# Gate logits of attention 0 on VectorE, side work of attentions 2 and 3 in pieces of a slot, and three of four heads masked by GpSimd

## The diff under test

In attention 0 the router logits of a batch were made by TensorE: two transposes of the new state, a copy by ScalarE, matmuls with the gate, a copy by ScalarE. Now VectorE multiplies the new state with the gate's rows, laid out on all partitions, four experts of one tile at a time, and sums each product; one such operation stands in each of eight slots. In attentions 2 and 3 VectorE's row maxima stand first in each slot, and the joining of rows, the statistics, the normalisation, the writes of the state by ScalarE and their neighbours are cut into pieces that stand in slots of their own, with several offsets moved by two to four slots. In attention 3 GpSimd selects in three of four heads, where it was one of two.

```diff
@@ -59,8 +59,8 @@
...
-    F_AT, LG_AT = W_AT + 4, W_AT + 5
-    FIRST, LAST = X_AT, (NB - 1) * U + LG_AT + 1
+    G_AT = W_AT + 1
+    FIRST, LAST = X_AT, (NB - 1) * U + G_AT + 4 * TB
@@ -86,7 +86,7 @@
...
-        newT = sb("newT", [P, SEQ])
+        gates, gated = sb("gates", [P, E, P]), sb("gated", [P, E // 2, P])
@@ -107,7 +107,7 @@
...
-                      (onward["gate"][:], onward["gate_in"])]
+                      (gates[:].rearrange("p e c -> p (e c)"), w["gate_row"].partition_broadcast(P))]
@@ -234,9 +234,6 @@
...
-                        if (b := at(q, F_AT)) is not None:
-                            pe.wait_ge(onward_ready, b + 1)
-                            return
@@ -290,7 +287,6 @@
...
-                    after(pe, lg_out, before(LG_AT, n + LAG_PV))
@@ -299,19 +295,6 @@
...
                     i.then_inc(weighed, 1)
-
-                def turn_new(b):
-                    pe.wait_ge(x_done, TB * (b + 1))
-                    for t in range(TB):
-                        i = nc.tensor.transpose(psM[:, 0, t * P:(t + 1) * P], x_state[:, TB * b + t, :], consts["ident"][:])
-                    i.then_inc(onward_psum, 1)
-
-                def logits(b, slot):
-                    pe.wait_ge(onward_ready, b + 1)
-                    pe.wait_ge(o_ready, min(SLOTS, slot - LAG_PV))
-                    for t in range(TB):
-                        i = nc.tensor.matmul(psO[:, 1, t * E:(t + 1) * E], newT[:, t * P:(t + 1) * P], onward["gate"][:], start=True, stop=True)
@@ -332,16 +315,11 @@
...
-                    if (b := at(slot, F_AT)) is not None:
-                        bank_free(slot, False)
-                        turn_new(b)
...
-                    if (b := at(slot, LG_AT)) is not None:
-                        logits(b, slot)
@@ -383,29 +361,15 @@
...
-                def take_new(b):
-                    act.wait_ge(onward_psum, b + 1)
-                    after(act, lg_psum, b)
-                    nc.scalar.activation(newT[:], psM[:, 0, :], ACT.Copy).then_inc(onward_ready, 1)
-
-                def take_logits(b, slot):
-                    act.wait_ge(lg_psum, b + 1)
-                    after(act, weighed, min(SLOTS, slot - LAG_PV))
-                    nc.scalar.activation(onward["logit"][:, TB * b:TB * (b + 1), :], psO[:, 1, 0:TB * E].rearrange("p (t e) -> p t e", e=E), ACT.Copy).then_inc(lg_out, 1)
...
-                    if (b := at(slot, LG_AT + 1)) is not None:
-                        take_logits(b, slot)
...
-                    if (b := at(slot, F_AT)) is not None:
-                        take_new(b)
@@ -476,6 +440,19 @@
...
+                def gate_x(b, q):
+                    t, some = q // 2, slice(E // 2 * (q % 2), E // 2 * (q % 2 + 1))
+                    if b == 0 and q == 0:
+                        dve.wait_ge(in_rest, IN_REST)
+                    dve.wait_ge(x_done, TB * b + t + 1)
+                    after(dve, lg_out, 2 * TB * b + q)
+                    nc.vector.tensor_tensor(gated[:], x_state[:, TB * b + t, :].unsqueeze(1).to_broadcast([P, E // 2, P]), gates[:, some, :], ALU.mult).then_inc(gate_done, 1)
+
+                def sum_logits(b, q):
+                    t, some = q // 2, slice(E // 2 * (q % 2), E // 2 * (q % 2 + 1))
+                    dve.wait_ge(gate_done, 2 * TB * b + q + 1)
+                    nc.vector.tensor_reduce(onward["logit"][:, TB * b + t, some], gated[:], AX.X, ALU.add).then_inc(lg_out, 1)
@@ -495,6 +472,11 @@
...
+                    for q in range(2 * TB):
+                        if (b := at(slot, G_AT + 2 * q)) is not None:
+                            gate_x(b, q)
+                        if (b := at(slot, G_AT + 2 * q + 1)) is not None:
+                            sum_logits(b, q)
@@ -512,11 +494,12 @@
...
     ON_AT, Y_AT = OT_AT + 6, OT_AT + 9
-    F_AT = Y_AT + (20 if causal else 11)
+    F_AT = Y_AT + (22 if causal else 11)
     LG_AT = F_AT + 2
     SLOTS = NB * H
-    GET_AT, NORM_AT = X_AT - 35, X_AT - 15
-    JOIN_AT, STATS_AT = (X_AT - 18, X_AT - 17) if last["K"] else (X_AT - 21, X_AT - 17)
+    SPLIT_AT = QK_AT + 5
+    GET_AT, NORM_AT = X_AT - 37, X_AT - 12
+    JOIN_AT, STATS_AT = (X_AT - 16, X_AT - 14) if last["K"] else (X_AT - 21, X_AT - 14)
     FIRST, LAST = GET_AT, SLOTS - H + LG_AT + 3
     B0 = P if causal else SEQ
@@ -599,11 +582,11 @@
...
         def by_select(n):
 
-            return n % 2 == 0
+            return n % 4 != 3
 
         def selects(n):
 
-            return (n + 1) // 2
+            return n - n // 4
@@ -731,9 +714,9 @@
...
                     for step in range(4):
-                        if (b := at(s, QK_AT + 3 + step)) is not None:
+                        if (b := at(s, SPLIT_AT + step)) is not None:
                             split_qk(b, step)
-                    if (b := at(s, Y_AT + 4)) is not None:
+                    if (b := at(s, Y_AT + 6)) is not None:
                         root_var(b)
@@ -917,11 +900,11 @@
...
-                def take_qk(b):
-                    act.wait_ge(qk_psum, b + 1)
-                    after(act, split, 4 * (b - 1))
-                    for j in range(2):
-                        nc.scalar.activation(qk[:, b % 2, j * SEQ:(j + 1) * SEQ], psX[:, j, :], ACT.Identity, bias=bqk[:, j:j + 1]).then_inc(qk_ready, 1)
+                def take_qk(b, j):
+                    if j == 0:
+                        act.wait_ge(qk_psum, b + 1)
+                        after(act, split, 4 * (b - 1))
+                    nc.scalar.activation(qk[:, b % 2, j * SEQ:(j + 1) * SEQ], psX[:, j, :], ACT.Identity, bias=bqk[:, j:j + 1]).then_inc(qk_ready, 1)
@@ -954,33 +937,35 @@
...
-                def write_last(b):
-                    act.wait_ge(l_rooted, 4 * b + 4)
-                    for tile in range(TB):
-                        nc.scalar.activation(x_state[:, TB * b + tile, :], ly(b)[:, tile, :], ACT.Identity, bias=lshift[:, b % 2, tile:tile + 1],
-                                             scale=lrstd[:, b % 2, tile:tile + 1]).then_inc(x_ready, 1)
-
-                def write_x(b):
-                    act.wait_ge(rooted, 4 * b + 4)
-                    for t in range(TB):
-                        nc.scalar.activation(x_state[:, TB * b + t, :], y[:, t, :], ACT.Identity, bias=shift[:, t:t + 1], scale=rstd[:, t:t + 1]).then_inc(x_done, 1)
+                def write_last(b, tile):
+                    if tile == 0:
+                        act.wait_ge(l_rooted, 4 * b + 4)
+                    nc.scalar.activation(x_state[:, TB * b + tile, :], ly(b)[:, tile, :], ACT.Identity, bias=lshift[:, b % 2, tile:tile + 1],
+                                         scale=lrstd[:, b % 2, tile:tile + 1]).then_inc(x_ready, 1)
+
+                def write_x(b, t):
+                    if t == 0:
+                        act.wait_ge(rooted, 4 * b + 4)
+                    nc.scalar.activation(x_state[:, TB * b + t, :], y[:, t, :], ACT.Identity, bias=shift[:, t:t + 1], scale=rstd[:, t:t + 1]).then_inc(x_done, 1)
...
-                    if (b := at(s, NORM_AT + 4)) is not None:
-                        write_last(b)
-                    if (b := at(s, Y_AT + 9)) is not None:
-                        write_x(b)
+                    for t in range(TB):
+                        if (b := at(s, NORM_AT + 4 + t)) is not None:
+                            write_last(b, t)
+                        if (b := at(s, Y_AT + (12 if causal else 9) + t)) is not None:
+                            write_x(b, t)
...
-                        take_qk(b)
-                    if (b := at(s, V_AT + 2)) is not None:
+                        take_qk(b, 0)
+                        take_qk(b, 1)
+                    if (b := at(s, V_AT + 4)) is not None:
@@ -1011,41 +996,46 @@
...
-                def normalise(b):
...
+                def normalise(b, t):
+                    o = (psA, psB)[t][:].rearrange("p g (j c) -> p (g j) c", c=32)
+                    dve.wait_ge(ot_psum, TB * b + t + 1)
+                    if t == 0:
+                        after(dve, on_psum, b)
+                    nc.vector.reciprocal(rinv[:, t, :], o[:, :, HD]).then_inc(inverted, 1)
+                    dve.wait_ge(inverted, TB * b + t + 1)
+                    nc.vector.tensor_tensor(On[:, t, :].rearrange("p (h c) -> p h c", h=H), o[:, :, 0:HD],
+                                            rinv[:, t, :].unsqueeze(2).to_broadcast([P, H, HD]), ALU.mult).then_inc(normed, 1)
...
+                def add_y(b):
                     dve.wait_ge(y_psum, b + 1)
                     dve.wait_ge(xb_ready, b + 1)
                     after(dve, x_done, TB * b)
                     nc.vector.tensor_tensor(y[:], psB[:, 0:TB, :], xb[:, b % 2], ALU.add).then_inc(y_steps, 1)
+
+                def norm_stats(b):
                     dve.wait_ge(y_steps, 5 * b + 1)
                     for t in range(TB):
                         nc.vector.bn_stats(stats[:, t, :], y[:, t, :]).then_inc(y_steps, 1)
+
+                def norm_moments(b):
```

(44 more changed lines are left out.)

## What the kernel has to compute

```python
def _L0_attn_ref(x, ...):                      # H, HD = 16, 64
    Q, K, V = projections of x, reshaped to heads
    scores = jnp.einsum('bnhd,bmhd->bhnm', Q, K)
    scores = scores * (SCALE * adaptive_scale)[None, :, None, None] / TEMP
    w = jax.nn.softmax(scores, axis=-1)
    attn = jnp.einsum('bhnm,bmhd->bnhd', w, V).reshape(B, N, H * HD)
    y = x + (attn @ Wo.T + bo)
    return (y - mu) / jnp.sqrt(var + EPS) * gamma + beta

def _L0_ffn_ref(inputs, gate_w, ...):          # 8 experts, top 1
    logits = jnp.einsum('td,ed->te', tokens.astype(jnp.float32), gate_w)
    ...

def _L3_attn_ref(hidden_states, ...):          # N_HEAD, D = 16, 8; _L2_attn_ref is alike, without the mask
    w = jnp.einsum('bhnd,bhmd->bhnm', q, k) * jax.lax.rsqrt(float(D))
    mask = jnp.tril(jnp.ones((S, S), dtype=jnp.float32))
    w = jnp.where(mask > 0, w, NEG)
    w = jax.nn.softmax(w, axis=-1)
    attn = jnp.einsum('bhnm,bhmd->bhnd', w, v)
    ...

# x is (16, 256, 128), float32
x = _layernorm(x + _L0_attn_ref(x, ...))       # then the same with L0_ffn, L1_attn, L1_ffn,
...                                            # L2_attn, L2_ffn, L3_attn
x = _layernorm(x + _L3_ffn_ref(x, ...))
```

## Where the time went without the edit

| | before |
|---|---|
| median of 3 runs | 2918.98 us (2911.59 to 2920.91) |
| profiled execution | 2925.58 us, of which the span is 2923.9 us |
| TensorE busy, share of the span | 79% |
| VectorE, ScalarE, GpSimd busy | 50%, 50%, 47% |
| mean granted TensorE clock | 0.893 of full speed |

### One profiled run, no edit

How to read it: one execution, slowest core, us unless ns; L and a number is a source line. 1 busy time by engine, 2 the same in 40 slices (tenths; PEclk the granted TensorE clock), 3 DMA queues, 4 the chain that set the end, 5 groups by cost and what they waited for, 6 DMA issues and landing times. The chain is left out here.

```text
span 2923.9 us, 52306 instructions
## 1 busy us (share of the span) xinstructions
PE 2323.7 (79%) x17722; PEld 1627.0 (56%) x17722; DVE 1450.9 (50%) x4042; ACT 1472.9 (50%) x3688; POOL 1377.3 (47%) x2196
## 2 busy tenths in 40 slices
PE   6999999995466999981399589996996999736860
PEld 4666666663464666650399545553553677425740
DVE  3555555554015999983133266772003666421743
ACT  4666666663245999980022146774221666512421
POOL 2444444443317888734533465631003676362255
PEclk9999999998685999995699788998997999867975
DMA  3000000002113222203111143320002333110212
GB/s 137 1 1 1 1 1 1 1 1 71 58 51 97 74 74 74 70 1 114 49 49 48 55 123 87 99 71 8 0 0 73 105 94 90 34 48 27 87 58 62
DMA packets 100387, 153.41 MB, mean 52 GB/s; under 512 B 16850, under 2 KB 69988, under 8 KB 93092
## 3 DMA queue, kind: packets, MB, share of 16 engines
q1 hardware_dynamic: 88356, 128.32, 14.2%
q0 software_dynamic: 11776, 21.81, 2.5%
HBM read 99.85 MB, written 48.24 MB: 51 GB/s over the span
## 5 line engine op out<-in xcount | busy, mean ns | idle before, releaser
L181 POOL TENSOR_SCALAR A_prob<-A_prob,A_rinv 128x256 f32<-128x256 f32 x512 | 235.4, 478 | 372.7 <-DVE A_rinv L433 372.7
L1008 DVE TENSOR_REDUCE A_nmax<-A_S 128x2 f32<-128x512 f32 (+1 forms) x512 | 309.1, 621 | 184.0 <-PE A_S L787 87.2
L939 ACT ACTIVATE A_PT<-A_E 128x512 f32<-128x512 f32 (+1 forms) x512 | 273.1, 547 | 149.5 <-PE A_E L810 66.1
L428 DVE TENSOR_REDUCE A_nmax<-A_S 128x2 f32<-128x512 f32 x256 | 164.8, 685 | 161.2 <-PE A_S L271 161.2
L371 ACT ACTIVATE A_prob<-A_S,A_nmax 128x256 f32<-128x256 f32 x512 | 234.8, 477 | 4.9 <-DVE A_nmax L428 4.9
L1825 POOL COPY L_wr<-L_w 128x1024 f32 (+1 forms) x144 | 104.3, 726 | 246.9 <-PE L_k L1899 124.7
L1818 POOL DMA_INDIRECT sent<-x_state,row x160 | 154.6, 966 | 118.8 <-DVEq L2074 71.0
L1590 DVE TENSOR_SCALAR_CACHE_REDUCE A_D<-A_S 128x256 f32<-128x256 f32 x512 | 193.4, 416 | 17.2 <-PE A_S L1373 12.6
L1596 DVE COPY A_PT<-A_T 128x512 f32<-128x512 f32 x256 | 174.8, 685 | 19.3 <-PE A_T L1386 18.9
L1386 PE MATMUL A_T<-ident_sb,A_D 128*128 128x128 f32 x1024 | 161.3, 281 | 27.2 <-ACT A_D L1515 14.6
L1992 ACT ACTIVATE L_silus<-L_k 128x512 f32<-128x512 f32 x72 | 43.0, 597 | 261.8 <-PE L_k L1895 261.8
(11 more groups left out here) (383 smaller groups left out, 5984.4 us busy)
## 6 DMA issues: line engine op xcount, KB each, us to landing
A_QS<-stack_q SPq DMA_DIRECT2D x144, 192.0 KB
A_KS<-stack_k SPq DMA_DIRECT2D x144, 192.0 KB
L_xe<-sent SPq DMA_DIRECT2D x46, 256.0 KB
results<-L_ye SPq DMA_DIRECT2D x46, 256.0 KB
stack_q<-A_parts SPq DMA_DIRECT2D x48, 192.0 KB
stack_k<-A_parts SPq DMA_DIRECT2D x48, 192.0 KB
L_w<-f_w SPq DMA_DIRECT2D x24, 256.0 KB, 10.3
sent<-A_zeros SPq DMA_DIRECT2D x9, 512.0 KB
```

What stands on the lines that cost most here:

```text
L181: nc.gpsimd.tensor_scalar(prob[:, n % NP, j, t, :], prob[:, n % NP, j, t, :], rinv[:, n % NP, j, t:t + 1], 1.0, ALU.mult, ALU.mult).then_i ...
L428: nc.vector.tensor_reduce(nmax[:, n % NP, j, :], psS[n % 2][j][:], AX.X, ALU.max, negate=True).then_inc(maxed, 1)
L939: nc.scalar.activation(PT[:, n % RING, :], psE[n % 2][:, 0:BLOCKS, :].rearrange("p a b -> p (a b)"), ACT.Exp, scale=scale).then_inc(expd, 1)
L1008: nc.vector.tensor_reduce(nmax[:, b % 2, :, h], view, AX.X, ALU.max, negate=True).then_inc(maxed, 1)
```

## On the chip

Change in run time: -0.46%.

| | before | after |
|---|---|---|
| median of 19 runs each | 2916.11 us (2907.97 to 2929.26) | 2906.47 us (2896.25 to 2918.16) |
| ratio | | 0.9954, 95% interval 0.994 to 0.9967 |
| profiled execution, its span | 2925.58 us, 2923.9 us | 2913.36 us, 2911.6 us |
| TensorE, VectorE, ScalarE, GpSimd busy | 79, 50, 50, 47% | 79, 52, 50, 49% |
| mean granted TensorE clock | 0.893 | 0.885 |

A forecast was written before the change was run, and what follows sets the result against it. TensorE was taken to bound attentions 0, 2 and 3, in attention 2 with waits for VectorE's row maxima. Savings of 12 + 8 + 11 = 31 us, a few lost to GpSimd's bursts, gave 2890 us, range 2872 to 2914.

The forecast's parts named there:

- Attention 0, forecast at 12 us net: Attention 0: TensorE loses the router's transposes and logit matmuls, VectorE's 88 us of added operations mostly hide; net 12 us saved.
- 14 us for 96 matmul instructions: Attention 0: two transposes and four logit matmul instructions a batch go, priced at 98.03 us for 655 instructions.
- 4.7 us for a wait that disappears: Attention 0: the projections no longer wait for the turned state, saving 4.7 us.
- 3 us at the end: End of attention 0: the last batch's eight VectorE operations run alone, about 3 us more than the transposed way.
- 4 us at the start: Kernel start: ScalarE waits for a 512 KB gate row load in place of 4 KB, about 4 us at 100 GB/s.
- Attention 2, forecast at 8 us: Attention 2: row maxima ahead of side work cut into one-slot pieces save half of TensorE's wait, 8 us.
- Attention 3, forecast at 11 us: Attention 3: 128 mask matmuls go, at 0.083 us of TensorE's time each, saving 11 us.
- GpSimd keeps up: Attention 3: GpSimd, 71% busy, gets 64 more selections of 409 ns, 26 us, and should just keep up.
- The strongest way to the other side: Attention 0: VectorE's extra operations delay row maxima and copies; if half of 88 us reaches TensorE, time ends near 2932 us.

## Afterwards

### Why the prediction was right in attention 0, and wrong in attention 2 and in a size

The whole change was forecast to save 29 us and saved 13.4 us (9.6 to 17.5). The time, 2906.47 us, lay inside the range given, but the gain was less than half the forecast: one of its three terms came to nothing and one was twice too large. The larger part of the gain comes from attention 0, where TensorE no longer makes the router's logits: 11.5 us in the profile, and 7.6 us (3 to 12) when that change was timed alone. The rest comes from attention 3, 5 us in the profile and 6 us (2 to 10) timed alone.

- **Attention 0, forecast at 12 us net: right in kind and in its sum, with two terms off that cancel.** The forecast was 14 us for 96 matmul instructions and 4.7 us for a wait that disappears, less 3 us at the end and 4 us at the start. Measured in the profiles: the loop fell from 662.6 to 645.0 us (17.6), the end got 4.1 us longer, the larger gate load cost 1.3 us, the last write of the state came 0.6 us later after the last weighing. The 4 us were too much because the 100 GB/s they were worked out with is a mean over the first 100 us; over the first 30 us the kernel before moved 251 GB/s. VectorE's added operations, 64 of 774 ns and 64 of 672 ns or 92.5 us in all, hid in the loop: VectorE is busy 70 us of 100, and TensorE 98.89.
- **Attention 2, forecast at 8 us: this step failed.** It said that TensorE waits for row maxima because of the order of VectorE's work, so that putting row maxima first, and cutting the side work into pieces behind them, would save half of that wait. The order does make a wait: with the indexed gathers replaced by plain loads from another queue, the new order brings a steady batch from 18.2 to 16.6 us and attention 2 from 286.0 to 262.2 us. But in the batches in which GpSimd gathers rows, TensorE's signals reach VectorE and ScalarE late in either order, by 1.7 to 2.4 us in the old one and 2.4 to 2.9 us in the new one. In the kernel after TensorE then waits some 1.6 us, and the granted clock falls in the stretch after it (0.83 over 10 us). From the fifth on such a batch takes 19.9 to 20.5 us in the kernel after, where a batch without gathers takes 16.6 us. In five profiles with gathers attention 2 took 293.3, 291.5 and 297.2 us in the old order, and 298.3 and 287.5 us in the new one: 294.0 and 292.9 us in the mean. The gain of the new order was lost in the batches with gathers. GpSimd's time isn't what does it: with memsets of 951 ns in the gathers' place attention 2 took 262.8 us.
- **Attention 3, forecast at 11 us: right in kind, half in size.** The term that was mis-sized is the 0.083 us for each of 128 mask matmuls, the mean of all instructions of that stretch, among them float32 ones and those of 256 columns. With GpSimd's larger share of the selections alone, steady batches fell from 17.35 to 16.87 us with eight mask matmuls less, 0.060 us each, and two instructions of that kind start 0.06 us after one another in the trace. All of attention 3 fell from 263.7 to 258.6 us, less than 128 times 0.060 us, as its first three batches saved nothing. The Trainium skill, page TensorE: Matmul & The Clock Gate, section Back-to-back issue gap, has about 81 ns for a sustained pair of weight load and matmul of 128 columns and about 56 ns for a matmul by itself. The 0.06 us measured here are near the second, though each of these matmuls has a weight load of its own; the measurement decides.
- **GpSimd keeps up: right.** It is busy 80 us of 100 in attention 3, and between 2270 and 2480 us TensorE has no wait for its selections.
- **The strongest way to the other side,** VectorE's added work holding TensorE up in attention 0 until the kernel is slower, did not come: between 100 and 680 us TensorE waits 0.4 us for VectorE.

By the profiles, what held is 11.5 + 5 us and about nothing for attention 2, 16.5 us, inside the timed interval of the whole change.

What is not settled: why the signals come late. The replaced loads differ from the gathers in two things, the queue that issues them and the indices; they were not tried one by one. The traces speak for late signals and not for late matmuls: in the batch shown, the updates of a turned score, of eight weighing matmuls and of two transposes behind it come at 1792.09, 1792.19 and 1792.23 us, much closer together than the 0.64 us that the weighing takes by its record. But the ends of matmuls are modelled, and no experiment separates the two. Nor is it shown why the clock fell in some executions and not in others, or whether the new order makes that likelier; two profiles of it are too few.

### What to carry to other kernels

When a wait names an engine, look at whether that engine started late itself, and at what it waited for: here VectorE was named, but once a batch it idled 2.67 us for a matmul that had ended by its record, while gathers were being issued. A batch with gathers and one without, in the same trace, hint at what the gathers cost before anything is rearranged (803 against 884 matmul instructions in 100 us in the kernel before). Price an instruction that goes by its own kind, from the starts of two in a row, not by the mean of the stretch: the mean was 0.083 us, the price 0.060 us.

### What the runs showed of the hardware that was not expected

- While GpSimd issues four gathers of 128 rows each, updates of TensorE's semaphores come late in each steady batch, the latest by 1.7 to 2.9 us; with plain loads from SyncE's queue none is over 0.05 us late. Taking the gathers out of one attention of the kernel after shortened the profiled span by 45.6 us (2911.6 to 2866.0 us), of which 36 us lie between the first and the last score of that attention.
- After the wait of 1.68 us in the kernel after, the granted clock fell, and so it did once a batch, six times in a row, 20 us apart. It fell in both orders, and not in every execution: over 100 us in the batches with gathers the mean clock was 0.97, 1.00 and 0.90 in the three profiles with the old order and 0.92 and 0.91 in the two with the new, and 1.00 in all three without gathers. The time varies with the clock: of 19 executions of the kernel after, the six fastest (2896.25 to 2900.03 us) had a mean clock of 0.890 or 0.891 over the whole span, and the six slowest (2909.72 to 2918.16 us) one of 0.884 to 0.886.
- With the clock held at 1.00, late signals alone cost little in the old order: 18.5 to 19.0 us a batch with gathers in one profile, 18.2 us without.
